# Pairwise field interaction and MLP: 24 instead of 22 of 50 weight batches worked by samples

### Which function is being tuned?

```python
e = jnp.stack([tbl_f[ids[:, f]] for f in range(40)], axis=1)      # 2048 x 40 x 64
p = e[:, rowidx]                                                  # 780 pairs (i, j), i < j
q = e[:, colidx]
z = jnp.einsum('bie,fie,bif->bi', p, param, q)                    # 2048 x 780
h = jnp.concatenate([z, dense_ctx], axis=1)                       # 2048 x 796
h = jnp.maximum(h @ W_top1 + b_top1, 0.0)                         # 512
h = jnp.maximum(h @ W_top2 + b_top2, 0.0)                         # 256
y = h @ W_top3
```

### What was edited?

`SECOND` is the first pair of fields whose second half of rows is worked by samples as well. Going from 14 to 12 gives 24 sample batches and 26 field batches where there were 22 and 28. The rule for the order then yields one sample batch after each field batch from the third on, and the last batch of a chunk is a sample batch, where it was a field batch. VectorE sums 9 of the sample batches (before: 8), ScalarE 15 (before: 14). The sum of the very last field batch, which already stands behind the loop, is left out of the list of sums within it.

```diff
-SECOND = 14
+SECOND = 12
...
-DVE_SUMS = [1, 4, 7, 9, 12, 15, 18, 20]
+DVE_SUMS = [i for i in range(NS) if i % 8 in (1, 4, 6)]
 ACT_SUMS = [i for i in range(NS) if i not in DVE_SUMS]
...
     for _b, (_kind, _x) in enumerate(BATCHES):
-        if _kind == "fields":
+        if _kind == "fields" and (_c, _x) != (NCH - 1, NF - 1):
             _next = BATCHES[(_b + 1) % NB][0]
             SUM_AT[NU * _c + BATCH * _b + (6 if _next == "samples" else 5)] = (_c, _x)
```

### What did one profiled run look like?

One profiled execution on the slowest core, in us unless ns is written; L12 is line 12 of the kernel. 1 busy time (PEld: TensorE's weight loads), 2 busy tenths in 40 slices (PEclk: granted clock), 3 DMA queues, 4 the chain that ended last, 5 costly groups with the idle time before them and its releaser, 6 DMA issues.

```text
span 1332.6 us, 21674 instructions
## 1 busy us (share of the span) xinstructions
PE 1206.3 (91%) x5664; PEld 420.0 (32%) x5664; DVE 1063.9 (80%) x932; ACT 942.6 (71%) x7305; POOL 605.8 (45%) x646
## 2 busy tenths in 40 slices
PE   1457898889989999999999999999999999999979
PEld 0112233223323333333333333333333333333323
DVE  0226898879998888799899878789899878899970
ACT  0016796878857786788867786688885877689861
POOL 5666555555554555555555555555555544000000
PEclk9868899999999999999999999999999999999989
DMA  4112222222222222222222222222222222111200
GB/s 131 37 32 60 60 66 59 68 58 59 74 60 66 59 60 66 60 61 64 67 68 67 59 60 58 58 59 67 66 66 68 59 57 56 40 48 49 57 2 0
DMA packets 50547, 77.66 MB, mean 58 GB/s; under 512 B 14004, under 2 KB 14260, under 8 KB 50296
## 3 DMA queue, kind: packets, MB, share of 16 engines
q1 hardware_dynamic: 29936, 55.26, 14.5%
q0 software_dynamic: 20480, 21.01, 8.1%
q10 hardware_dynamic: 8, 0.01, 0.0%
HBM read 76.22 MB, written 0.01 MB: 57 GB/s over the span
## 4 chain that ended last, share of the span: by engine, by line
PE 61%; DVE 4%; issue 1%; ACT 1%; DMA 0%; POOL 0%; DVEq 0%; ACTq 0%
PE ring L541 19%; PE ring L547 17%; PE z_ps L560 10%; PE aux L479 6%; DVE prod L469 2%; PE aux L511 2%; PE ring L479 2%; PE aux L486 2%; ACT act_prod L394 1%; DVE act_prod L469 1%; PE ring L542 1%; DVE dve_prod L469 1%; PE aux L493 1%; PE ring L486 1%; PE ring L548 1%
## 5 line engine op out<-in xcount | busy, mean ns | idle before, releaser
L394 ACT ACTIVATE act_prod<-act_prod 128x64 f32<-128x64 f32 x3584 | 856.9, 243 | 97.9 <-DVE act_prod L469 63.6
L394 ACT ACTIVATION_READ_ACCUMULATOR act_prod<-act_prod 128x1 f32 x3584 | 678.1, 189 | 5.0 <-issue 4.5
L469 DVE TENSOR_TENSOR prod<-ring,emb 128x1024 f32<-128x1024 f32 x448 | 519.4, 1214 | 145.9 <-PE ring L542 132.6
L347 POOL DMA_INDIRECT stage<-tbl,idx x384 | 363.0, 945 | 322.2 <-issue 185.3
L541 PE MATMUL ring<-emb,raw 64*128 64x512 f32 x896 | 449.5, 624 | 27.1 <-issue 10.7
L542 PE MATMUL ring<-emb,raw 64*128 64x512 f32 x896 | 449.6, 624 | 0.0
L547 PE MATMUL ring<-raw,emb 64*128 64x512 f32 x704 | 376.1, 633 | 12.0 <-DVE prod L469 7.0
L548 PE MATMUL ring<-raw,emb 64*128 64x512 f32 x704 | 376.2, 634 | 0.0
L347 POOL DMA_INDIRECT kept<-tbl,idx x256 | 242.1, 946 | 200.5 <-issue 106.1
L469 DVE TENSOR_TENSOR act_prod<-ring,kept 128x1024 f32<-128x1024 f32 x224 | 263.2, 1214 | 56.8 <-PE ring L548 33.5
L541 PEld LDWEIGHTS ring<-emb,raw 64*128 64x128 f32 x896 | 156.6, 190 | 264.5 <-issue 177.3
(11 more groups left out here) (33 smaller groups left out, 206.2 us busy)
## 6 DMA issues: line engine op xcount, KB each, us to landing
raw<-param_b SPq DMA_DIRECT2D x200, 256.0 KB
stage<-tbl,idx POOLq DMA_INDIRECT x384
kept<-tbl,idx POOLq DMA_INDIRECT x256
W<-W1g SPq DMA_DIRECT2D x1, 1792.0 KB
W<-W2t SPq DMA_DIRECT2D x1, 512.0 KB
idx<-ids_t SPq DMA_DIRECT2D x1, 240.0 KB, 4.2
z<-dense_t SPq DMA_DIRECT2D x4, 32.0 KB
idx<-ids_t SPq DMA_DIRECT2D x1, 80.0 KB, 1.8
```

The lines of the kernel that those rows point to most:

```text
L347: pool.indirect_dma_start(to[:, t, E * (f % 2) : E * (f % 2) + E], None, tables[f], bass.IndirectOffsetOnAxis(ap=idx[:, c, f, t : t + 1], ...
L394: op = act.activation(part, part, ACT.Copy, accum_out=sums[:, t, at : at + 1])
L469: dve.tensor_tensor(to, ring[:, n % RING, :, :], by, ALU.mult).then_inc(prod_done, 1)
```

### How long did it take before?

| | before |
|---|---|
| median of 3 runs | 1327.28 us (1323.18 to 1329.29) |
| profiled execution, its own time | 1334.37 us |
| span of the profiled execution | 1332.6 us |
| TensorE busy | 1206.3 us (91%) |
| VectorE busy | 1063.9 us (80%) |
| ScalarE busy | 942.6 us (71%) |
| 300 to 600 us of the span: TensorE, VectorE, ScalarE busy | 287.53, 263.73, 228.44 us |
| 900 to 1200 us of the span: TensorE, VectorE, ScalarE busy | 294.88, 265.87, 236.19 us |

### Did it help?

About level: a run takes 0.36% more time than it did.

The changed kernel takes 1332.74 us (median of 42 runs), against 1327.35 us for 42 runs of the kernel before. The ratio is 1.0036, with a 95% interval of 1.0023 to 1.0049: slower by 4.8 us, between 3.1 and 6.5. The plain difference of the two medians, 5.4 us, lies within that. The two profiled executions do not show this difference. The span of after is 1330.0 us, near the middle of its runs, and the one of before, 1332.6 us, comes from an execution that was itself 7 us above the median. So the two spans are not compared here; stretches with the same work are.

The account below looks back on a forecast made before the run. The prediction took TensorE to bound the steady part and summed 1327.3 - 12.7 (TensorE's work) + 4.5 (the end) + 2 (stalls from VectorE's reductions) = 1321 us, with 8 chances in 10 between 1311 and 1332.

Parts of the forecast that it names:

- the gain that was to pay for it: Over the kernel apart from its end: TensorE's 12.7 us saved, less 2 us of new stalls, 10.7 us.
- 12.7 us less of TensorE's work: Eight field batches turned into sample batches: TensorE saves 1.92 - 0.33 = 1.59 us each, about 12.7 us, on the path.
- bound by TensorE: Steady part: VectorE idles 145.9 us before field products alone, TensorE waits on VectorE only a few us a row.
- The end: Before the last turn: without the field batch's four units behind the last sample batch, TensorE's 3.7 us wait grows by 4.5.
- VectorE's reductions: 16 more reductions, 19.3 us: most falls into VectorE's idle time, 2 us become new stalls on TensorE at the three-place ring.
- ScalarE's added sums: 16 added sums, about 62 us, fit into ScalarE's idle time, as it is busy for 71% of the span.
- The rival path to slower: VectorE in the steady part passes on 16 of its 19.3 us: about 1335 us; slower by over 0.5% had chance 0.14.

### Why was the prediction wrong?

The forecast was 1321 us, and the change made the kernel slower, by 4.8 us (3.1 to 6.5), ratio 1.0036. The main cause is the end of the program. The last batch is now a sample batch, and ScalarE sums it: four units of sixteen accumulating activations, 3.8 us a unit, while TensorE waits 12.5 us before it may turn the sums and begin the last layers. From VectorE's last product to the end of the span it is 52.7 us, where it was 46.4: 6.3 us more, of which 4.5 us can be laid to the new order of the batches. Swapping only the last two batches of each chunk of the old kernel, with the old shares of batches, made it slower by 0.51% (0.23 to 0.79), with the same 12.5 us wait. In the changed kernel, with the last sample batch of each chunk summed by VectorE, the stretch fell to 47.5 us, and the time was that of the old kernel (ratio 0.9988, 0.9961 to 1.0016). The loss shows at all because the gain that was to pay for it, 10.7 us, did not come.

Point by point:

- **The step that failed: 12.7 us less of TensorE's work "lies on the path".** The prediction priced a field batch's selectors (the matmuls that sum its products) at 1.92 us and a sample batch's matmuls at 0.33 us more, and counted eight times the difference in full. The work did leave: 1664 selector records for 1792. The time did not. When the old kernel left out the selectors of two field batches in each chunk, 15.4 us of this work, it was faster by 2.1 us, with an interval from 1.1 us slower to 5.5 us faster. Even 154 us of selectors left out gave back only 39 us (23 to 55), about a quarter. Over the whole change, all that is not the end gained 1.5 us (-0.2 to 3.2) if the whole 6.3 us count as the end, and nothing (-2.0 to 1.4) if only 4.5 do, where the forecast had 12.7 - 2 = 10.7 us.
- **Why it had looked bound by TensorE.** The prediction set VectorE's 145.9 us of idle time before field products against TensorE's waits for VectorE of 5 to 7 us a row. Neither number meant that. Of the 145.9 us only 43.8 lie between 300 and 1200 us; 100.7 us are the first 300 us, the stretch in which TensorE waits for the gathered rows (68.5 us over the kernel, all but a few of them there). And TensorE's rows (L541 are the matmuls of field batches, L547 those of sample batches), 96 to 98% busy in the steady part, hide its waits, since a matmul's record is longer than the time after which the next can follow. In the timeline of TensorE in the old kernel, two units whose ring places are free start their passes 0.43 us apart, in records of 0.59 us:

```profile
1281.13 0.59 PE L541 MATMUL ring<-emb,raw 64*128 64x512 f32 x1
...
1281.56 0.59 PE L541 MATMUL ring<-emb,raw 64*128 64x512 f32 x1
...
1281.99 0.59 PE L541 MATMUL ring<-emb,raw 64*128 64x512 f32 x1
...
1282.42 0.59 PE L541 MATMUL ring<-emb,raw 64*128 64x512 f32 x1
```

  Passes of sample batches that nothing holds start at the same spacing, here in the steady part of the old kernel:

```profile
401.57 0.59 PE L547 MATMUL ring<-raw,emb 64*128 64x512 f32 x1
...
402.00 0.59 PE L547 MATMUL ring<-raw,emb 64*128 64x512 f32 x1
...
402.43 0.59 PE L547 MATMUL ring<-raw,emb 64*128 64x512 f32 x1
```

  So a unit of either kind, two passes, needs 0.86 us, and the 0.33 us by which the prediction held a sample batch to be dearer came from the lengths of the records, not from work. In the changed kernel, a few units before the end, the units start 1.13 us apart, which is exactly VectorE's spacing of products, and yet their rows carry no idle time:

```profile
1272.93 0.69 PE L547 MATMUL ring<-raw,emb 64*128 64x512 f32 x1
...
1273.47 0.59 PE L547 MATMUL ring<-raw,emb 64*128 64x512 f32 x1
...
1274.07 0.69 PE L547 MATMUL ring<-raw,emb 64*128 64x512 f32 x1
...
1274.60 0.59 PE L547 MATMUL ring<-raw,emb 64*128 64x512 f32 x1
...
1275.20 0.69 PE L547 MATMUL ring<-raw,emb 64*128 64x512 f32 x1
```

  A quarter of TensorE's time in this stretch is a wait that its busy share hides. Over the whole steady part it is less. An estimate from the old kernel's rows, 300 to 1200 us: 1190 passes at 0.43 us are 512 us, 1340 selectors at 1.85 us for sixteen are 155 us, and layers, transposes and turns are some 140 us. That is about 800 of 900 us, so TensorE waits for about a tenth of the time, and VectorE, busy for 790 of the same 900 us, is loaded almost alike. The weight loads show who held TensorE. These are rows of the waits of TensorE's weight loads in the old kernel, whole span:

```profile
PEld ring L547 <- DVE prod L469: 86.3, 111, 3.1
PEld ring L541 <- DVE prod L469: 48.2, 73, 2.0
...
PEld ring L547 <- DVE act_prod L469: 30.9, 40, 0.8
PEld ring L541 <- DVE act_prod L469: 25.2, 32, 2.1
```

  For the matmuls of L547 the same page named 7.0 us behind VectorE's `prod`, for their loads 86.3 us. The latter is no lost time as such, for loads run ahead of a busy array, but it says who released them. The Trainium skill, "Perfetto Trace Analysis", section "Identifying the Most-Contended Engine", states that the busy share of matmuls is no good measure of how close a kernel is to its limit. This case agrees. It gives as the reason that pipelined instructions look smaller in the trace; here the records, 0.59 us at a spacing of 0.43, are longer than what they cost, and the measurement decides.
- **The end, forecast as 4.5 us, was 6.3 by the mark of the last product.** The mechanism was right, and the size may have been: without a field batch behind the last sample batch, nothing covers ScalarE. The interval from the last product to the turn grew from 7.7 to 13.4 us, 5.7 us. Of this 4.5 us are the field batch's four products, as forecast, and 1.1 us is one of VectorE's reductions, which moved from before the mark to behind it. A further 0.6 us is the last first layer's matmuls, 26.50 us for 25.89, which came out at 25.06 us after a wait just as long in the old kernel with its last batches swapped, and so is not laid to the change. TensorE's wait itself went from 3.7 to 12.5 us, more than the loss, because before it also waited 2.3 us and worked on selectors for 1.9 us in that time.
- **VectorE's reductions, forecast as 2 us for 19.3 us of work.** In the old kernel sixteen more of them cost 4.1 us, with an interval from -0.1 to 8.4. So the term may have been right or too small. Reductions cut to a sixteenth of their products gave back about 15 us of some 128 (-4 to 35). So most of their time lay where VectorE would have waited anyway.
- **ScalarE's added sums, forecast as nothing.** ScalarE is busy for 75% of the span instead of 71%, and none of VectorE's waits, before or after, is put down to it. So the traces bear the forecast out for the steady part, though no run tried it alone. At the end ScalarE sets the time.
- **The rival path to slower**, VectorE passing on most of its reductions, is not needed for the loss, which is there with the old shares and a swapped end. That some of the reductions' time was passed on is not excluded.

What stays open is the exact pace of the steady part. Neither engine alone bounds it. VectorE needs 1.13 us for a product where TensorE needs 0.86 us for a unit, TensorE has selectors, transposes and layers on top, and three ring places lie between them. The runs fit an alternation in which each waits for the other in turn; that the three places cause it was argued, not tried.

### What carries over to other kernels?

Before counting removed matmuls as time, look at the spacing of their starts where nothing holds them and where they follow another engine: here a stretch without idle time held a quarter of waiting, and the steady part about a tenth. Where two engines hand work to each other through a few buffers, price a term by a small experiment that leaves it out, since here an eighth to a quarter of the removed time came back. And read the last batch by itself: what each engine still owes when the last product is done is paid in full, so the slowest way of summing does not belong at the end. Moving the last batch alone was not enough to end the wait here: ScalarE was then still busy with the batch before it, and TensorE waited 9.8 us.

### What did the runs show of the hardware?

The granted clock fell within the wait at the end. These are windows of the changed kernel around the turn (the value after POOL is the granted clock as a share of 2.4 GHz):

```profile
1276.00:1283.00 7.00, 2.18 (x18) 0.42 (x16) 7.00 (x7) 7.00 (x60) 0.00 (x0) 1.00 0.00 1
1283.00:1291.00 8.00, 0.29 (x2) 0.32 (x3) 0.04 (x1) 8.00 (x65) 0.00 (x0) 0.50 0.00 0
1291.00:1297.00 6.00, 6.00 (x11) 2.81 (x10) 0.00 (x0) 0.69 (x2) 0.00 (x0) 0.53 0.02 5
1297.00:1303.00 6.00, 6.00 (x15) 2.66 (x14) 0.00 (x0) 0.00 (x0) 0.00 (x0) 1.00 0.00 0
```

TensorE had finished its last selectors at 1278.2 us and stood idle. In the second stretch it was busy for only 0.29 us, at the level of 1.2 GHz, and the first matmuls of the last layers still ran mostly at that level (0.53) before the clock rose. The old kernel, with 3.7 us of waiting behind the last selectors, fell as well, to 0.53 from 1288 to 1294 us and 0.62 from 1294 to 1300 us. The same 56 records of the first layer took 25.89 us there, 26.50 in the change, and 25.06 in the old kernel with its last batches swapped, although that had the same 12.5 us wait. In the changed kernel with its last batch summed by VectorE they took 25.28 us, after a wait of 9.8 us. So the length of the wait did not order what the clock cost; it varied by about 1.4 us between single traces.
